# State-space phase: two banks for the rows of C, two for the decays; the norm chain on GpSimd, the last columns copied by ScalarE

## The diff under test

The rows of C alternate between two PSUM banks, and TensorE may write the row of state n once state n-2 has been multiplied, not n-1. The decays rotate over two banks in place of three, so ScalarE writes those of unit u once unit u-2 has been scanned, not u-3. The small operations of the double norm, five of them on VectorE before, stand on GpSimd directly behind the first power, all at state 3 and at state 7. The copies of the last columns go to ScalarE, behind the decays of the next state, and the scans that overwrite or read them wait for them. The diff without its lists of semaphore names:

```diff
@@ -1476,7 +1476,7 @@
 
 
 
-        YBANK, CBANK, DABANK, PROD = banks[0:2], banks[2], banks[3:6], banks[6:8]
+        YBANK, CBANK, DABANK, PROD = banks[0:2], banks[2:4], banks[4:6], banks[6:8]
         UNITS, RING, DBU_RING, HALVES_S = 2 * SSM_N, 4, 6, 2 * NB
         GROUP, GROUPS = 2, SSM_N // 2
@@ -1498,15 +1498,15 @@
             "tensor": [("h", -1), ("c0", 1), ("c1", 2), ("g", 3), ("ts", 6), ("bc", 7), ("dt", 8), ("result", 10), ("norm", 13)],
             "scalar": [("h", 0), ("c0", 2), ("c1", 3), ("g", 5), ("silu", 6), ("ts", 7), ("xn0", 7), ("bc", 8), ("dt", 9),
                        ("exp", 10), ("ln", 11), ("mid", 11), ("xn1", 12), ("norm", 14)],
-            "vector": [("stats0", 2), ("rms0", 3), ("scale0", 5), ("stats1", 6), ("rms1", 7), ("scale1", 9), ("w", 11), ("result", 13)],
-            "gpsimd": [("y0", 1), ("y1", 2), ("pow0", 3), ("rpow0", 4), ("bias", 5), ("pow1", 7), ("rpow1", 8), ("rest", 9),
+            "vector": [("stats0", 2), ("stats1", 6), ("w", 11), ("result", 13)],
+            "gpsimd": [("y0", 1), ("y1", 2), ("pow0", 3), ("bias", 5), ("pow1", 7), ("rest", 9),
                        ("low", 12), ("sum", 12), ("delta", 13), ("du", 14)]}
         SSM_FIRST = {
             "tensor": ("norm", "h", "c0", "c1", "g", "ts", "bc", "dt"),
             "scalar": ("xn0", "xn1", "norm", "h", "c0", "c1", "g", "silu", "ts", "bc", "dt", "exp", "ln", "mid"),
-            "vector": ("stats0", "rms0", "scale0", "stats1", "rms1", "scale1", "w"),
-            "gpsimd": ("pow0", "rpow0", "pow1", "rpow1", "rest", "low", "sum", "delta", "du")}
-        LN_PIECES = ("stats0", "rms0", "scale0", "stats1", "rms1", "scale1", "pow0", "pow1", "rpow0", "rpow1", "xn0", "xn1", "norm")
+            "vector": ("stats0", "stats1", "w"),
+            "gpsimd": ("pow0", "pow1", "rest", "low", "sum", "delta", "du")}
+        LN_PIECES = ("stats0", "stats1", "pow0", "pow1", "xn0", "xn1", "norm")
         DONE_PIECES = ("result", "bias")
@@ -1578,22 +1578,10 @@
             V = nc.vector
 
             def prep(what, c):
-                if what[:-1] in ("stats", "rms", "scale"):
+                if what[:-1] == "stats":
                     i = c * 2 + int(what[-1])
-                if what[:-1] == "stats":
+                    e.wait_ge(s_nb, i)
                     ln_vector_stats(e, i + ln0, i, negate=True)
-                elif what[:-1] == "rms":
-                    e.wait_ge(ln_rstd_done, i + (ln0 + 1))
-                    V.tensor_tensor(D["ms"][:, :], ln_rstd[:, :], ln_rstd[:, :], ALU.mult).then_inc(s_rms, 1)
-                    e.wait_ge(s_rms, i * 4 + 1)
-                    V.tensor_tensor(D["ms"][:, :], D["ms"][:, :], ln_mv[:, :, 1], ALU.mult).then_inc(s_rms, 1)
-                    e.wait_ge(s_rms, i * 4 + 2)
-                    V.tensor_scalar(D["ms"][:, :], D["ms"][:, :], 1e-6, None, ALU.add).then_inc(s_rms, 1)
-                elif what[:-1] == "scale":
-                    e.wait_ge(s_rpow, i + 1)
-                    V.tensor_tensor(ln_rstd[:, :], ln_rstd[:, :], D["ms2"][:, :], ALU.mult).then_inc(s_rms, 1)
-                    e.wait_ge(s_rms, i * 4 + 4)
-                    V.tensor_tensor(ln_nb[:, :], ln_nm[:, :], ln_rstd[:, :], ALU.mult).then_inc(s_nb, 1)
                 elif what == "w":
                     e.wait_ge(s_exp, c + 1)
                     V.scalar_tensor_tensor(D["ez"][:, :, :], D["uz"][:, :, :], 1.0, D["ez"][:, :, :],
@@ -1618,22 +1606,23 @@
                     u = c * UNITS + 2 * n + blk
                     e.wait_ge(s_da, u + 1)
                     e.wait_ge(s_dbu, u + 1)
-                    V.tensor_tensor_scan(D["st"][:, u % RING, :], DABANK[u % 3][:, :], D["dbu"][:, u % DBU_RING, :],
+                    if c % 2 == 0 and 2 * n >= RING:
+                        e.wait_ge(s_last, c // 2 * UNITS + 2 * n + blk + 1 - RING)
+                    elif c and 2 * n < RING:
+                        e.wait_ge(s_last, (c + 1) // 2 * UNITS)
+                    V.tensor_tensor_scan(D["st"][:, u % RING, :], DABANK[u % 2][:, :], D["dbu"][:, u % DBU_RING, :],
                                          D["last"][:, 2 * n + blk:2 * n + blk + 1] if c % 2 else 0.0,
                                          ALU.mult, ALU.add).then_inc(s_scan, 1)
                 if n == 0 and c:
                     finish(c - 1)
                 u = c * UNITS + 2 * n
                 e.wait_ge(s_scan, u + 2)
-                if c % 2 == 0:
-                    for blk in range(2):
-                        V.tensor_copy(D["last"][:, 2 * n + blk:2 * n + blk + 1], D["st"][:, (u + blk) % RING, W - 1:W])
                 e.wait_ge(s_bc, c * SSM_N + n + 1)
                 for blk in range(2):
                     u = c * UNITS + 2 * n + blk
                     if u >= RING:
                         e.wait_ge(s_acc, u + 1 - RING)
-                    V.tensor_tensor(D["sc"][:, u % RING, :], D["st"][:, u % RING, :], CBANK[:, :], ALU.mult).then_inc(s_mult, 1)
+                    V.tensor_tensor(D["sc"][:, u % RING, :], D["st"][:, u % RING, :], CBANK[n % 2][:, :], ALU.mult).then_inc(s_mult, 1)
 
             V.memset(D["hp"][:, 0, :, 0:SSM_K - 1], 0.0).then_inc(s_const, 1)
             def opened(*stages):
@@ -1650,15 +1639,23 @@
             G = nc.gpsimd
 
             def prep(what, c):
-                if what[:-1] in ("pow", "rpow"):
+                if what[:-1] == "pow":
                     i = c * 2 + int(what[-1])
-                if what[:-1] == "pow":
                     if i:
                         e.wait_ge(xn_ready, i + ln0)
                     ln_pool(e, i + ln0)
-                elif what[:-1] == "rpow":
-                    e.wait_ge(s_rms, i * 4 + 3)
-                    G.tensor_tensor(D["ms2"][:, :], D["ms"][:, :], minus_half[:, 0:SUP], ALU.pow).then_inc(s_rpow, 1)
+                    e.wait_ge(ln_rstd_done, i + (ln0 + 1))
+                    G.tensor_tensor(D["ms"][:, :], ln_rstd[:, :], ln_rstd[:, :], ALU.mult).then_inc(s_rms, 1)
+                    e.wait_ge(s_rms, i * 5 + 1)
+                    G.tensor_tensor(D["ms"][:, :], D["ms"][:, :], ln_mv[:, :, 1], ALU.mult).then_inc(s_rms, 1)
+                    e.wait_ge(s_rms, i * 5 + 2)
+                    G.tensor_scalar(D["ms"][:, :], D["ms"][:, :], 1e-6, None, ALU.add).then_inc(s_rms, 1)
+                    e.wait_ge(s_rms, i * 5 + 3)
+                    G.tensor_tensor(D["ms2"][:, :], D["ms"][:, :], minus_half[:, 0:SUP], ALU.pow).then_inc(s_rms, 1)
+                    e.wait_ge(s_rms, i * 5 + 4)
+                    G.tensor_tensor(ln_rstd[:, :], ln_rstd[:, :], D["ms2"][:, :], ALU.mult).then_inc(s_rms, 1)
+                    e.wait_ge(s_rms, i * 5 + 5)
+                    G.tensor_tensor(ln_nb[:, :], ln_nm[:, :], ln_rstd[:, :], ALU.mult).then_inc(s_nb, 1)
                 elif what == "bias":
                     e.wait_ge(xn_ready, c * 2 + (ln0 + 2))
                     at = slice(c * SPB, (c + 1) * SPB)
@@ -1800,10 +1797,18 @@
                     u = c * UNITS + 2 * n + blk
                     if n == 0:
                         e.wait_ge(s_delta, 2 * c + blk + 1)
-                    if u >= 3:
-                        e.wait_ge(s_scan, u - 2)
-                    S.activation(DABANK[u % 3][:, :], D["delta"][:, c % 2, blk, :], ACT.Exp,
+                    if u >= 2:
+                        e.wait_ge(s_scan, u - 1)
+                    S.activation(DABANK[u % 2][:, :], D["delta"][:, c % 2, blk, :], ACT.Exp,
                                  scale=D["negA"][:, blk, n:n + 1]).then_inc(s_da, 1)
+
+            def back(c, n):
+                if c % 2 == 0:
+                    for blk in range(2):
+                        u = c * UNITS + 2 * n + blk
+                        e.wait_ge(s_scan, u + 1)
+                        S.activation(D["last"][:, 2 * n + blk:2 * n + blk + 1], D["st"][:, u % RING, W - 1:W],
+                                     ACT.Copy).then_inc(s_last, 1)
 
             S.preload_act_table(ACT.Ln)
             S.activation(D["negA"][:, :, :], ssm_A_log[:, :, :], ACT.Exp).then_inc(s_neg, 1)
@@ -1812,7 +1817,7 @@
             e.wait_ge(s_const, 1)
             e.wait_ge(s_neg, 2)
             e.sem_inc(xT_ready, NSUP)
-            ssm_order("scalar", prep, 1, front, nothing, opening)
+            ssm_order("scalar", prep, 1, front, back, opening)
             opening(4, 7)
 
         def ssm_tensor(e, ln0, opening):
@@ -1879,8 +1884,9 @@
             def front(c, n):
                 if n == 0:
                     e.wait_ge(s_low, c + 1)
-                e.wait_ge(s_mult, c * UNITS + 2 * n)
-                T.matmul(CBANK[:, :], ssm_sel[:, n, :], D["bc"][:, c % 2, :], start=True, stop=True).then_inc(s_bc, 1)
+                if c * SSM_N + n > 1:
+                    e.wait_ge(s_mult, c * UNITS + 2 * n - 2)
+                T.matmul(CBANK[n % 2][:, :], ssm_sel[:, n, :], D["bc"][:, c % 2, :], start=True, stop=True).then_inc(s_bc, 1)
 
             def back(c, n):
                 if n == 0:
```

(10 more changed lines are left out.)

## The program it belongs to

```python
def _L1_attn_a_ref(x, ...):          # x is already layer-normed
    xn = x * rsqrt(mean(x * x) + EPS) * norm_scale
    hidden, gate = split(xn @ in_w + in_b)
    conv = silu(causal depthwise conv of hidden, 4 taps, + conv_b)
    xpj = conv @ xproj_w
    ts, Bm, Cm = xpj[..., :64], xpj[..., 64:80], xpj[..., 80:]
    delta = softplus(ts @ dt_w + dt_b)
    A = -exp(A_log)
    def step(state, inp):            # over the 1024 tokens of a batch
        dA = exp(A[None, :, :] * d_t[:, :, None])
        new = dA * state + d_t[:, :, None] * B_t[:, None, :] * h_t[:, :, None]
        y = einsum("bin,bn->bi", new, C_t) + D * h_t
        return (new, y * g_t)
    return ssm @ out_w + out_b
```

## The kernel as it stood

| | |
|---|---|
| time, median of 3 runs (lowest, highest) | 2287.87 us (2285.02, 2294.49) |
| the profiled execution's own time | 2290.65 us |
| span of the profile | 2288.8 us |
| stretch of the 256 units | 946 to 1519 us of the span, 573 us |
| busy in that stretch: VectorE, TensorE, GpSimd, ScalarE | 524.81, 433.77, 423.83, 319.28 us |
| one odd half, 1161 to 1233 us: VectorE busy, granted clock | 69.20 of 72.00 us, 0.98 |
| one even half, 1090 to 1161 us: VectorE busy, granted clock | 60.16 of 71.00 us, 0.85 |
| VectorE idle in the stretch, ended by GpSimd's delta u B | 18.3 us, 8 times |
| the same, by GpSimd's first power of the norm | 13.6 us, 3 times |
| the same, by TensorE's row of C | 13.8 us, 4 times |
| the same, by ScalarE's decays | 0.5 us, 3 times |

### Profiler output for the unedited kernel

The page is one execution under the profiler, slowest core; times in us unless marked ns, Lnnn a source line. Parts: engine busy times, 40 slices in busy tenths (PEclk is TensorE's granted clock), DMA queues, the critical chain, the costliest instruction groups (busy, mean ns, idle before and its releaser), DMA issues. The chain is left out here.

```text
span 2288.8 us, 29363 instructions
## 1 busy us (share of the span) xinstructions
PE 1876.5 (82%) x8108; PEld 1243.6 (54%) x8108; DVE 1637.3 (72%) x3765; ACT 1252.7 (55%) x2153; POOL 1192.8 (52%) x1001
## 2 busy tenths in 40 slices
PE   7789999977999997567787788668896499978888
PEld 5667677755777775222242333346673265656666
DVE  5666666654676664489889899978886445656887
ACT  5466666533666665566465665436663333424665
POOL 1345555531555554567778668835553023433555
PEclk9789999959999998889899899999997689977999
DMA  6033233201333331111111111112230000001223
GB/s 155 1 99 107 94 109 102 89 1 41 101 104 104 101 104 46 56 47 65 56 58 62 47 65 65 65 42 80 84 93 10 0 1 1 1 1 56 84 83 111
DMA packets 82807, 148.31 MB, mean 65 GB/s; under 512 B 14967, under 2 KB 22388, under 8 KB 82676
## 3 DMA queue, kind: packets, MB, share of 16 engines
q1 hardware_dynamic: 82676, 146.79, 20.0%
HBM read 143.07 MB, written 3.67 MB: 64 GB/s over the span
## 5 line engine op out<-in xcount | busy, mean ns | idle before, releaser
L874 POOL TENSOR_TENSOR mlp_hl<-mlp_h,mlp_hh 128x512 fp32r<-128x512 f32 x416 | 536.0, 1290 | 443.0 <-ACT mlp_hh L820 430.3
L820 ACT ACTIVATE mlp_hh<-mlp_h 128x512 fp32r<-128x512 f32 x416 | 261.9, 630 | 243.1 <-PE bank L892 130.8
L890 PE MATMUL bank<-mlp_xh,f_hi 128*128 128x512 f32 x800 | 337.8, 422 | 64.3 <-DVE mlp_h L754 54.6
L1713 POOL TENSOR_TENSOR ssm_dbu<-ssm_du,ssm_bs 128x512 f32<-128x512 f32 x256 | 318.4, 1275 | 36.2 <-DVE ssm_st L1621 36.1
L742 DVE SCALAR_TENSOR_TENSOR bank<-bank,bu_sb,mlp_sil 128x512 f32<-128x512 f32 x256 | 193.8, 757 | 181.1 <-ACT mlp_sil L832 175.5
L892 PE MATMUL bank<-mlp_xh,f_lo 128*128 128x512 f32 x800 | 317.1, 396 | 0.0
L891 PE MATMUL bank<-mlp_xl,f_hi 128*128 128x512 f32 x800 | 316.3, 395 | 0.0
L754 DVE TENSOR_TENSOR mlp_h<-bank,mlp_wb 128x512 f32<-128x512 f32 x384 | 265.6, 692 | 22.3 <-DVE bank L742 7.1
L1891 PE MATMUL bank<-ssm_sc,ident 128*128 128x512 f32 x512 | 268.9, 651 | 1.0 <-DVE ssm_sc L1636 1.0
L1805 ACT ACTIVATE bank<-ssm_delta,ssm_negA 128x512 f32<-128x512 f32 x256 | 171.3, 687 | 161.0 <-DVE ssm_st L1621 156.0
L890 PEld LDWEIGHTS bank<-mlp_xh,f_hi 128*128 128x128 f32 x800 | 152.3, 190 | 135.2 <-DVE mlp_h L754 83.8
(11 more groups left out here) (406 smaller groups left out, 3463.4 us busy)
## 6 DMA issues: line engine op xcount, KB each, us to landing
mlp_wb<-mlp_rows SPq DMA_DIRECT2D x512, 128.0 KB, 2.9
ssm_bs<-ssm_rows SPq DMA_DIRECT2D x64, 512.0 KB, 3.5
mlp_wb<-mlp_rows SPq DMA_DIRECT2D x128, 256.0 KB, 3.2
X<-in_L_attn_a_x SPq DMA_DIRECT2D x4, 512.0 KB, 5.8
out<-X SPq DMA_DIRECT2D x8, 256.0 KB, 3.7
st<-in_L_ffn_w SPq DMA_DIRECT2D x3, 512.0 KB, 5.0
mlp_rows<-mlp_wT SPq DMA_DIRECT2D x16, 64.0 KB
ssm_in_w<-in_L_attn_a_in_w SPq DMA_DIRECT2D x1, 256.0 KB
```

The costliest lines, as they stand in the source:

```text
L820: nc.scalar.activation(D["hh"][:, b, :], D["h"][:, b, :], ACT.Copy).then_inc(m_hh, 1)
L874: nc.gpsimd.tensor_tensor(D["hl"][:, b, :], D["h"][:, b, :], D["hh"][:, b, :].bitcast(FP32), ALU.subtract).then_inc(m_hl, 1)
L890: nc.tensor.matmul(dst, weights(k, q, 0), hi, start=start, stop=False)
L1713: G.tensor_tensor(D["dbu"][:, u % DBU_RING, :], D["du"][:, c % 2, blk, :], D["bs"][:, g % 2, n % GROUP, :], ALU.mult).then_inc(s_dbu, 1)
```

## On the chip

The kernel now needs 1.2% less time.

The kernel after takes 2264.28 us (median of 4 runs, 2260.02 to 2269.92), the kernel before beside it 2291.18 us: a ratio of 0.9883, 95% interval 0.9844 to 0.9923. That is 26.9 us less.

The account below looks back on a forecast made before the run. VectorE was taken to bound the state-space phase, busy 524.81 of 573 us. Copies 8 us plus norm chain 22 us minus decay banks 9 us made 21 us less: 2267 us, range 2250 to 2285.

Parts of the forecast that it names:

- VectorE bounds the phase, and behind state 7 a wait for GpSimd's chain returns: VectorE busy 524.81 of 573 us; of 7.3 us lost at state 7, most returns one state later, 2.4 us kept.
- The chain as a whole, 22 us: Norm chain off VectorE: state 7's wait, product with second power, cheaper state 3; 7.3 us a batch, three times.
- The copies, 8 us: Last-column copies hold up VectorE's multiply by 0.13 us a state in 64 states of even halves; moving them saves 8 us.
- Two banks for the decays cost 9 us: ScalarE starts its pieces one scan, 1.2 us, later; delays in odd and even halves bring 9 us back.
- The stall behind silu in the odd halves: Silu with table loads holds ScalarE; the decays behind it come about 1 us late in four odd halves.
- The 1.6 us near the softplus products of the even halves: With two decay banks, decays near the softplus products come about 1.6 us late, three times.
- the stalls of several us in each half, over 40 us in all: ScalarE's pieces waiting for TensorE stall the scan in eight halves; kernel about 2300 us; slower by over 0.5% given 0.11.
- The second bank for C removes little: C's row was late only when TensorE was busy with other pieces; no saving entered the sum.

## Afterwards

### Why the prediction was right in its size and wrong in its parts

The forecast was 2267 us, 21 us less; 2264.28 us were measured, 26.9 us less than the runs beside it. The main cause of the gain is the move of the norm's small operations from VectorE to GpSimd: with this part alone the stretch of the scans, from the first one to the last product with D, fell from 572.6 to 539.6 us, further than with the whole change (540.9 us), and with it alone undone the stretch was 566.4 us. In the time of the whole kernel this part alone gave a ratio of 0.9914 (0.9890 to 0.9939), the whole change 0.9883 (0.9844 to 0.9923), and everything but this part 0.9938 (0.9914 to 0.9962); blocks of unchanged code, which moved by several us from profile to profile, lie in these ratios too.

- **VectorE bounds the phase, and behind state 7 a wait for GpSimd's chain returns: right.** The forecast put the next delta u B 4.8 us behind the start of GpSimd's first power; in the trace after it ended 4.77 us behind it (1121.29 to 1126.06). It counted four small operations beside the two powers where there are five; from the start of the first power to the product they took 3.53 us, where 3.6 were estimated. In the second even half states 7 and 8 together fell from 14.73 to 11.13 us, 3.6 us where 2.4 were forecast.
- **The chain as a whole, 22 us: the mis-sized term.** Moved alone, with the banks and the copies of before, it brought 33.0 us. Missing from the sum was TensorE, in two places.

  The first is the start of GpSimd's power, which the forecast took from the trace before as it stood. There, VectorE's small operations ahead of state 6 left TensorE idle for 3.77 us, its next four sums took 3.62 us in place of 1.88 and its projection 2.57 in place of 1.93 (granted clock 0.50 from 1118.0 to 1124.8 us; 1.00 in this place with the chain moved), and ScalarE, whose normalization the power needs, waited 2.52 us for it. With the chain moved ScalarE did not wait there, and the power began 1.12 us behind VectorE's multiply of state 7 in place of 3.67. Over the three even halves with a norm, states 7 and 8 gave 14.3 us where the forecast had 7.2.

  The second place is state 12. VectorE's stop at state 7 left TensorE idle for 5.92 us, its next matmuls ran at half pace (3.62 us for four in place of 1.88), and it was late with the C row of state 12. In the two even halves that also have the output products, that state fell from 8.80 to 5.60 and from 8.60 to 5.80 us, together 6.0 us; the first half has none of these, and gained 8.7 us in all against 12.6 and 11.0 us.

  The other states together gave 2.1 us less than forecast; one of them is state 11, where VectorE's softplus step now meets GpSimd's products: the state grew by 0.8 us a half.
- **The copies, 8 us: this step failed.** The plain states of the even halves do go from 3.69 to 3.57 us. But with the copies put back on VectorE alone, the stretch grew by 0.9 us only; and with one bank for C and three for the decays, moving them to ScalarE made it 1.0 us longer (539.6 to 540.6). With the copies VectorE reaches the wait behind the norm chain, and the softplus step that GpSimd's products hold up at state 11, later, and loses less time at both. The forecast added up what leaves the bound engine, over states whose half has a wait further on that ends at a time set by others.
- **Two banks for the decays cost 9 us: about right, 6.7 us.** This is what the third bank gave back when it was added to the kernel with one C bank. The stall behind silu in the odd halves was foreseen at 1 us and measured at 1.15 us (state 7: 3.69 to 4.84), in three halves and not four, as the last half prepares nothing. The 1.6 us near the softplus products of the even halves did not appear; 0.7 us at state 8 did. Nor did the stalls of several us in each half, over 40 us in all, by which the kernel would have become slower.
- **The second bank for C removes little: this step failed.** Beside two decay banks, going back to one C bank cost 6.4 us: 0.7 us at state 4 of three odd halves, 0.4 to 0.8 us at state 4 of the even ones, and up to 1.1 us at state 12 of even ones. The row no longer waits for the multiply ahead of it, so TensorE's sums and pieces start earlier. Going back with both banks at once gave 540.6 us against 540.9: the exchange is worth nothing.
- **The prologue was left out.** All six steps behind the first power now stand in series on GpSimd, and the first scan came 2.0 us later behind the start of the phase (56.41 us in place of 54.38). It came 56.3 to 56.4 us behind it in all five kernels with the chain on GpSimd, and 54.1 to 54.4 us in the three with it on VectorE.

In the stretch the forecast of 21 us stands against 31.7 us: 7 us of the 8 for the copies were not there, 11 us more came from the chain, and the cost of the decay bank, 9 us in the sum, was paid by the C bank. That makes 34 us and not 31.7, since the parts do not simply add. That the sum came near is in part luck: misses in both directions cancelled. The kernel as a whole lies nearer to the forecast, with 26.9 us, as the prologue cost 2.0 us and the blocks of unchanged code differ by some us between runs. With the chain left on VectorE the other parts together gave 6.2 us (566.4 against 572.6), and with it moved they cost 1.3 us (540.9 against 539.6); they and the chain work on the same waits.

How the chain's cost on VectorE divides is known in part. Undoing its move alone cost 25.5 us, and with its operations asked for one state later 10.0 of these went. Of them 6.2 us went at states 7 to 10, where VectorE no longer asked for the power ahead of a scan it could have made, and 6.2 us at state 12, where TensorE was no longer as late; 2.1 us came back at state 15. The other 15.5 us go with the operations themselves, which still held VectorE for 30.0 us in six chains for 5 us of work. What the slower TensorE adds to these was not taken apart.

### What to carry to other kernels

A tiny operation on the bound engine can cost many times its work: price it by its mean duration and by what it waits for in the trace, and move it to the engine that makes its inputs. In a program of fixed order, an engine that stops early for another's result also stops what feeds on it, so look one engine further, at the idle time and the pace behind the wait. Do not add up savings in a stretch that contains a wait ending at a time set elsewhere; undo each part alone and see what remains.

### What the runs showed of the hardware

VectorE's operations on 128x4 elements took 0.16 to 0.17 us with GpSimd idle (in the prologue of the phase, chain on VectorE), and up to 3.64 us while it ran products from and to SBUF. In the kernel with the chain on VectorE asked for later, timeline of 1119 to 1146 us:

```profile
1139.27 7.42 POOL L1714 TENSOR_TENSOR ssm_dbu<-ssm_du,ssm_bs 128x512 f32<-128x512 f32 x6
...
1141.85 1.28 DVE L1637 TENSOR_TENSOR ssm_sc<-ssm_st,bank 128x512 f32<-128x512 f32 x2
1143.06 3.64 DVE L1594 TENSOR_TENSOR ln_rstd<-ln_rstd,ssm_ms 128x4 f32<-128x4 f32 x1
```

The last of these began inside GpSimd's fourth product of six and ended with the sixth (1146.70 and 1146.69). The two multiplies from 1141.85 on, which have one of their inputs in PSUM, took their usual 0.64 us each under the same products. The Trainium skill, "SBUF — State Buffer", section "Who interferes with whom", says that a VectorE instruction with two SBUF inputs contends with a GpSimd instruction that reads SBUF, and that whoever issues first gets the shared port pair for the whole instruction while the other blocks. The trace agrees on who is blocked and who is not. It differs in how long: VectorE's instruction was held not only to the end of the fourth product (1144.22), but over two further products that GpSimd began while it waited. The softplus step at state 11, also with two SBUF inputs, took 1.22 us in the kernel before, where no operation of GpSimd falls on it; in the kernel after it took 2.36 to 2.37 us in the three even halves with a norm, where a product of GpSimd does, and still 1.22 us in the other halves.

The mLSTM block, whose code is the same in all kernels, took 169.8 to 188.8 us in the eight profiles, a spread of 19 us, larger than most of the parts tried here. The linear recurrence took 85.6 us in the profiles of before and after, and 93.0 to 93.1 us in those of the six variants. Whether this goes with the build or with the execution was not tried.
